# Self-attention of a decoder layer: the product with the values turned around, and the softmax division moved ahead of the transposes

### What does this kernel compute?

```python
B, L, D, H = (32, 64, 512, 32); HD = D // H      # 16
def _L0_attn_ref(x, Wq, bq, Wk, bk, Wv, bv, Wo, bo):
    q = (x @ Wq.T + bq).reshape(b, l, h, hd).transpose(0, 2, 1, 3)
    k = (x @ Wk.T + bk).reshape(b, l, h, hd).transpose(0, 2, 1, 3)
    v = (x @ Wv.T + bv).reshape(b, l, h, hd).transpose(0, 2, 1, 3)
    scores = jnp.einsum('bhqd,bhkd->bhqk', q, k) / math.sqrt(hd)
    scores = jnp.where(jnp.tril(jnp.ones((l, l), bool)), scores, -jnp.inf)
    att = jax.nn.softmax(scores, axis=-1)
    out = jnp.einsum('bhqk,bhkd->bhqd', att, v)
    return out.transpose(0, 2, 1, 3).reshape(b, l, d) @ Wo.T + bo
x = _layernorm(x + _L0_attn_ref(x, ...))
x = _layernorm(x + _L0_xattn_ref(x, ctx_4096, ctx_4096, ...))
x = _layernorm(x + _L0_ffn_ref(x, ...))
```

### What does the change do?

The values become the stationary operand (32 columns: two heads of 16) and the transposed weights the moving one (64 columns), so that the result comes out as rows of features by tokens, in the form that the projection wants. The transposes of the result (`oT` on TensorE) go. The column of ones goes with them: VectorE sums each exponentiated score tile over the keys and takes the reciprocal, and GpSimd multiplies the tile with it before it is transposed. The scores of pairs u = 2, 3 and of the next tile's u = 0 are issued earlier on TensorE, the two halves of `kq` stand together, and ScalarE's exponentials of a pair stand one pair earlier in its order.

```diff
@@ -117,16 +116,15 @@
         kT = sb("kT", [P, DC, TOK])
         wv, woT = kT[:, :, 0:HW], kT[:, :, HW:2 * HW]
         k_diag = sb("k_diag", [P, DC, HC // 2, TOK])
-        v_diag = sb("v_diag", [P, 4, H // 2, 2 * VW])
+        v_diag = sb("v_diag", [P, 4, H // 2, 2 * HD])
         mask = sb("mask", [P, L])
         neg_max = sb("neg_max", [P, 8, HC])
         prob = sb("prob", [P, 8, 512])
         probT = sb("probT", [P, 2, 512])
-        inv_sum = sb("inv_sum", [P, 2, 16])
-        o = sb("o", [P, 2, D])
+        row_sum, inv_sum = sb("row_sum", [P, 8, HC]), sb("inv_sum", [P, 8, HC])
         landed = sb("landed", [P, 2])
-        oT_hi = sb("oT_hi", [P, DC, P], F32R)
-        oT_lo = sb("oT_lo", [P, DC, P], F32R)
+        oT_hi = sb("oT_hi", [P, 2, DC, P], F32R)
+        oT_lo = sb("oT_lo", [P, 2, DC, P], F32R)
 
         w_hi = [sb(f"w_hi{i}", [P, DC, D], F32R) for i in range(3)] + [wo_hi]
         w_lo = [sb(f"w_lo{i}", [P, DC, D], F32R) for i in range(3)] + [wo_lo]
...
@@ -282,13 +279,22 @@
                 pool.tensor_tensor(scores, scores, neg_max[:, s, :].unsqueeze(2).broadcast_to([P, HC, L]),
                                    ALU.add).then_inc(shift_done, 1)
 
+            def divide(t, s):
+                pool.wait_ge(rowinv_done, 8 * t + s + 1)
+                weights = prob[:, s, :].rearrange("p (h k) -> p h k", k=L)
+                pool.tensor_tensor(weights, weights, inv_sum[:, s, :].unsqueeze(2).broadcast_to([P, HC, L]),
+                                   ALU.mult).then_inc(prob_ready, 1)
+
             def attention(t, last):
-                for s in range(8):
-                    shift(t, s)
-                    if s == 1 and not last:
+                for u in range(4):
+                    for s in range(2):
+                        shift(t, 2 * u + s)
+                    for s in range(2):
+                        divide(t, 2 * u + s)
+                    if u == 0 and not last:
                         low_x(t + 1)
                 if last:
-                    pool.wait_ge(shift_done, 8 * NT)
+                    pool.wait_ge(prob_ready, 8 * NT)
                     low_first_pair()
                 residual(t)
 
...
@@ -366,10 +372,9 @@
                 act.activation(probT[:, s % 2, :], T(s), ACT.Copy).then_inc(probT_done, 1)
 
             def oT(t, p):
-                act.wait_ge(oT_done, 2 * t + p + 1)
+                act.wait_ge(av_done, 8 * t + 4 * p + 6)
                 act.wait_ge(proj_done, 2 * t + p + 1)
-                act.activation(oT_hi[:, :, :], T(p).rearrange("p (c t) -> p c t", c=DC), ACT.Copy)\
-                   .then_inc(oThi_ready, 1)
+                act.activation(oT_hi[:, p, :, :], O(p), ACT.Copy).then_inc(oThi_ready, 1)
 
             def last_diagonal(heads):
 
...
@@ -406,14 +411,14 @@
                                    kq_bank(odd)[:, 0:DC * HW].rearrange("p (j c) -> p j c", c=HW),
                                    ACT.Copy, scale=HW ** -0.5).then_inc(cross.wvo_ready, 1)
 
-            def attention(t, first, last):
-                if not first:
-                    oT(t - 1, 1)
+            def attention(t, last):
+                for s in range(2):
+                    exp(t, s)
                 if not last:
                     act.wait_ge(v_done, 2 * t + 2)
                     split_x(t + 1)
                 for s in range(2):
-                    exp(t, s)
+                    exp(t, 2 + s)
                 if not last:
                     act.wait_ge(kdiag_ready, 16 * HC * (t + 1))
                 else:
@@ -421,28 +426,28 @@
                 for u in range(4):
                     for s in range(2):
                         evacuate(t, 2 * u + s)
-                    if last and u == 1:
-                        copy_wvo()
-                    if u < 3:
-                        for s in range(2):
-                            exp(t, 2 * u + 2 + s)
                     if not last:
                         kq(t + 1, u)
-                if last:
-                    exp_k(0, 0)
-                oT(t, 0)
-
-            attention(0, True, False)
+                    elif u == 0:
+                        copy_wvo()
+                    if u < 2:
+                        for s in range(2):
+                            exp(t, 2 * u + 4 + s)
+                    if u == 1:
+                        oT(t, 0)
+                    if last and u in (1, 2):
+                        exp_k(0, u - 1)
+                oT(t, 1)
+
+            attention(0, False)
             for n in range(3):
                 round_cross_operand(n)
             act.wait_ge(cross.ones_ready, 3)
             act.activation(cross.ones_r[:, :], cross.batch_ones[:, :], ACT.Copy).then_inc(cross.ones_rounded, 1)
             with act.Fori(1, NT - 1) as t:
-                attention(t, False, False)
+                attention(t, False)
             early_root()
-            attention(NT - 1, False, True)
-            exp_k(0, 1)
-            oT(NT - 1, 1)
+            attention(NT - 1, True)
 
         def attention_vector(dve, early_variances, early_terms, max_k, first_scores):
             dve.wait_ge(xThi_ready, 1)
...
@@ -493,24 +498,20 @@
                 dve.tensor_reduce(neg_max[:, s, :], prob[:, s, :].rearrange("p (h k) -> p h k", k=L), AX.X,
                                   ALU.max, negate=True).then_inc(max_done, 1)
 
-            def normalise(t, p):
-                dve.wait_ge(av_done, 8 * t + 4 * p + 6)
-                Oh = O[:, :, 0:16 * VW].rearrange("p n (h w) -> p n h w", w=VW)
-                dve.reciprocal(inv_sum[:, :, :], Oh[:, :, :, HD]).then_inc(dve_step, 1)
-                dve.wait_ge(dve_step, 2 * t + p + 1)
-                for n in range(2):
-                    ins = dve.tensor_tensor(
-                        o[:, p, 256 * n:256 * n + 256].rearrange("p (h d) -> p h d", d=HD), Oh[:, n, :, 0:HD],
-                        inv_sum[:, n, :].unsqueeze(2).broadcast_to([P, 16, HD]), ALU.mult)
-                ins.then_inc(o_ready, 1)
+            def row_sums(t, s):
+                dve.wait_ge(exp_done, 8 * t + s + 1)
+                dve.tensor_reduce(row_sum[:, s, :], prob[:, s, :].rearrange("p (h k) -> p h k", k=L), AX.X,
+                                  ALU.add).then_inc(rowsum_done, 1)
+                dve.wait_ge(rowsum_done, 8 * t + s + 1)
+                dve.reciprocal(inv_sum[:, s, :], row_sum[:, s, :]).then_inc(rowinv_done, 1)
 
             def oT(t, p):
                 dve.wait_ge(oThi_ready, 2 * t + p + 1)
-                dve.tensor_tensor(oT_lo[:, :, :], T(p).rearrange("p (c t) -> p c t", c=DC),
-                                  oT_hi[:, :, :].bitcast(F32), ALU.subtract).then_inc(oT_ready, 1)
+                dve.tensor_tensor(oT_lo[:, p, :, :], O(p), oT_hi[:, p, :, :].bitcast(F32), ALU.subtract)\
+                   .then_inc(oT_ready, 1)
 
             def y(t, p):
-                dve.wait_ge(proj_done, 2 * t + p + 2)
+                dve.wait_ge(proj_done, 2 * t + p + 3)
                 dve.wait_ge(xb_ready, t + 1)
                 dve.tensor_tensor(y1[:, bass.ds(2 * t + p, 1), :], proj(t, p).unsqueeze(1), xb[:, p:p + 1, :],
                                   ALU.add).then_inc(y_done, 1)
...
@@ -526,54 +527,58 @@
             def attention(t, first, last, early=False):
                 for s in range(2):
                     masked(t, s)
-                if not first:
-                    oT(t - 1, 1)
                 for s in range(2):
                     row_max(t, s)
                 if not first:
+                    y(t - 1, 0)
+                row_sums(t, 0)
+                if not first:
                     y_stats(t - 1, 0)
+                row_sums(t, 1)
                 v(t, 1)
                 if not last:
                     low_x(t + 1)
                 for u in range(1, 4):
                     for s in range(2):
                         masked(t, 2 * u + s)
+                    if u > 1:
+                        for s in range(2):
+                            row_sums(t, 2 * u - 2 + s)
                     for s in range(2):
                         row_max(t, 2 * u + s)
                     if u == 1 and not first:
                         y(t - 1, 1)
                         y_stats(t - 1, 1)
-                    if u == 2:
-                        normalise(t, 0)
+                if last:
+                    max_k(0, 0)
+                oT(t, 0)
+                for s in range(2):
+                    row_sums(t, 6 + s)
                 if first:
                     low_piece(len(pieces) - 1)
                 if early:
                     early_variances()
                 if last:
-                    max_k(0, 0)
-                normalise(t, 1)
-                oT(t, 0)
+                    max_k(0, 1)
+                    max_k(0, 2)
+                    y(t, 0)
+                oT(t, 1)
                 if not last:
                     v(t + 1, 0)
                     if early:
```

(113 more changed lines are left out.)

### Where does the old version spend its time?

How to read it: one execution, slowest core, us unless ns; L and a number is a source line. 1 busy time by engine, 2 the same in 40 slices (tenths; PEclk the granted TensorE clock), 3 DMA queues, 4 the chain that set the end, 5 groups by cost and what they waited for, 6 DMA issues and landing times.

```text
span 1024.0 us, 23597 instructions
## 1 busy us (share of the span) xinstructions
PE 999.8 (98%) x8276; PEld 745.5 (73%) x8276; DVE 742.8 (73%) x1411; ACT 575.5 (56%) x1185; POOL 453.6 (44%) x429
## 2 busy tenths in 40 slices
PE   7999999999998999999999999998999999999997
PEld 6888988888866666666666666675777777777774
DVE  3664475466679999999999999987585585585633
ACT  5443433443467777777777777777434434434333
POOL 3552333342254555555555555564453453453222
PEclk9999999999999999999999999999999999999999
DMA  8312201211312222222222233210000000000001
GB/s 271 58 44 42 61 20 41 61 32 50 62 43 53 67 67 67 67 67 67 67 67 67 67 75 75 71 27 1 1 1 22 0 20 20 0 20 20 1 21 42
DMA packets 61635, 49.26 MB, mean 48 GB/s; under 512 B 36768, under 2 KB 46752, under 8 KB 61600
## 3 DMA queue, kind: packets, MB, share of 16 engines
q1 hardware_dynamic: 61360, 48.59, 18.4%
q10 hardware_dynamic: 240, 0.20, 0.1%
HBM read 31.99 MB, written 4.19 MB: 35 GB/s over the span
## 4 chain that ended last, share of the span: by engine, by line
PE 92%; DVE 4%; DMA 1%; issue 1%; ACT 1%; SPq 0%; POOL 0%; ACTq 0%; DVEq 0%
PE ps L1768 19%; PE ps L581 17%; PE ps L1310 11%; PE ps L1778 9%; PE ps L1294 6%; PE ps L1284 6%; PE ps L1353 5%; PE ps L1329 5%; PE ps L638 3%; PE ps L615 3%; PE ps L625 3%; PE ps L1343 1%; PE ps L1301 1%; DMA y<-in_wvT 1%; PE ps L647 1%
## 5 line engine op out<-in xcount | busy, mean ns | idle before, releaser
L883 POOL TENSOR_TENSOR e<-e,q_inv 128x512 f32<-128x512 f32 x128 | 130.8, 1043 | 130.5 <-DVE q_inv L1110 130.5
L1530 POOL TENSOR_TENSOR h_lo<-h,h_hi 128x256 f16<-128x256 f32 x112 | 77.3, 692 | 175.6 <-ACT h_hi L1576 174.6
L282 POOL TENSOR_TENSOR prob<-prob,neg_max 128x512 f32<-128x512 f32 x64 | 67.5, 1075 | 178.2 <-DVE neg_max L493 178.0
L1310 PEld LDWEIGHTS ps<-ident,e 128*128 128x128 f32 x1024 | 115.0, 141 | 36.7 <-issue 21.9
L1572 ACT ACTIVATE gate<-ps 128x256 f32<-128x256 f32 x112 | 42.9, 383 | 173.6 <-PE ps L1768 173.5
L1310 PE MATMUL ps<-ident,e 128*128 128x128 f32 x1024 | 136.0, 276 | 2.7 <-DVE qs L1138 1.9
L1681 DVE TENSOR_TENSOR h<-ps,gate 128x256 f32<-128x256 f32 x112 | 45.3, 404 | 100.1 <-ACT gate L1572 100.1
L1768 PE MATMUL ps<-x2T_hi,wg 128*128 128x256 f16 x448 | 103.9, 273 | 1.5 <-DVE x2T_lo L1253 0.7
L1768 PE MATMUL ps<-x2T_hi,wu 128*128 128x256 f16 x448 | 103.9, 273 | 0.0
L1768 PE MATMUL ps<-x2T_lo,wu 128*128 128x256 f16 x448 | 103.9, 273 | 0.0
L1768 PE MATMUL ps<-x2T_lo,wg 128*128 128x256 f16 x448 | 103.9, 273 | 0.0
(11 more groups left out here) (213 smaller groups left out, 2484.5 us busy)
## 6 DMA issues: line engine op xcount, KB each, us to landing
c_raw<-in_ctx SPq DMA_DIRECT2D x32, 256.0 KB, 3.7
x_raw<-y SPq DMA_DIRECT2D x64, 128.0 KB, 2.3
xb<-in_x SPq DMA_DIRECT2D x8, 512.0 KB, 3.3
ctxT<-in_ctxT SPq DMA_DIRECT2D x32, 128.0 KB, 2.4
k_diag<-kT SPq DMA_DIRECT2D x61, 64.0 KB, 2.4
xT<-in_xT SPq DMA_DIRECT2D x7, 512.0 KB, 3.4
out<-result SPq DMA_DIRECT2D x7, 512.0 KB, 2.8
wg<-in_wgT SPq DMA_DIRECT2D x14, 128.0 KB, 2.7
```

Source lines behind the costliest of these rows:

```text
L282: pool.tensor_tensor(scores, scores, neg_max[:, s, :].unsqueeze(2).broadcast_to([P, HC, L]), ALU.add).then_inc(shift_done, 1)
L883: pool.tensor_tensor(es, es, q_inv[:, n, b, :].unsqueeze(2).broadcast_to([P, XH, HW]), ALU.mult)\
L1310: ins = pe.transpose(t_bank(b)[:, P * r:P * r + P], e[:, slot, b, P * r:P * r + P], ident[:, :])
L1530: pool.tensor_tensor(h_lo[:, f, :], h[:, f % 2, :], h_hi[:, f, :], ALU.subtract).then_inc(h_ready, 1)
```

### How fast was the old version?

| | |
|---|---|
| time, median of 3 | 1027.12 us (1026.56 to 1027.46) |
| the profiled execution | 1025.79 us, span 1024.0 us |
| busy share of the span | PE 98%, PEld 73%, DVE 73%, ACT 56%, POOL 44% |
| granted TensorE clock | 0.998 of full speed |
| chain that ended last | PE 92%, DVE 4%, DMA 1%, issue 1%, ACT 1% |

### What was predicted before the run?

TensorE, never idle where the change acts, was taken as the bound. Waits of 3.3 us less 0.88 us saved gave +2.4 us a steady tile; with less at the ends and contiguous projections, about +10 us: 1037 us, range 1019 to 1050.

### Faster or slower?

Change in run time: +2.7%.

The changed kernel took 1053.42 us (1052.51 to 1055.23, four runs) beside 1027.29 us for the kernel before in the same comparison: 26.1 us more. The ratio, as estimated over the executions, is 1.0274 with a 95% interval of 1.0256 to 1.0291; the two medians by themselves give 1.0254, so the kernel is 2.5 to 2.7% slower. The profiled execution has a span of 1053.4 us against 1024.0. That is 29.4 us, some 3 us more than the medians differ by, because the profiled execution of the changed kernel was the longest of its four.

What follows compares the result with a forecast made beforehand.

Steps and rivals of the forecast that it cites:

- The round trip: Attention, per pair of score tiles: subtractions, exponential, row sum, reciprocal, division, 4.6 us plus hand-overs, against about 4.8 us TensorE work.
- The waits in a steady tile: TensorE idle 1.4 us at the third scores; last pairs 1.5 to 2 us late; some 3.3 us a tile.
- TensorE's own work: TensorE in attention: about 35.45 us a tile after the change, 7 us less over eight tiles.
- the back transposes: Result transposes removed from TensorE: 0.44 us twice, 0.88 us a tile saved.
- the value products at their old price: Attention's value products on TensorE: 64 columns a record instead of 34 cost about the same, 32 against 33 ns.
- the first and last tiles have less of it: First and last attention tiles lose less than the steady state's +2.4 us a tile; no separate size given.
- the predicted 2.4 us: Steady attention tile: some 3.3 us of waits less 0.88 us saved, +2.4 us a tile.
- contiguous key projections: Key projections standing together on TensorE give a little time back; no separate size given.

### Why the direction was right and the size was not

The prediction was 1037 us, some 10 us more than before, with a range up to 1050; measured were 1053.4, some 26 more.

**Main cause.** The kernel became 26 us slower because every score tile now has to pass row sum, reciprocal and division, on VectorE and GpSimd, before TensorE may transpose it. The rest of the change is a small gain. With neither row sums nor division the changed kernel took 1020.2 us, 0.6% less than the 1027 of before; with the row sums alone 1029.8, with the division alone 1020.1, with both 1053.4. Neither engine is short of time (in a steady tile of 37.7 us GpSimd is busy 20.1 and VectorE 24.8): what costs is the length of the round trip in program order.

**The round trip.** The prediction named this mechanism: two subtractions, an exponential, a row sum with its reciprocal and a division, 4.6 us plus hand-overs, against 4.8 us of TensorE work per pair of score tiles. In the kernel before, the value products of the last two pairs of a tile start 4.98 us apart (154.88 and 159.86 us on its chain), so the 4.8 were 0.2 us too few, which changes nothing in the argument. The chain of waits of the changed kernel shows it from the second pair of a tile to the third (start us, us, what; L279 subtraction, L367 exponential, L503 row sum, L506 reciprocal, L285 division):

```profile
161.97 0.60 DVE row_sum L503
...
162.60 0.21 DVE inv_sum L506
...
162.88 0.79 POOL prob L285
...
163.88 0.37 POOL prob L285
...
164.88 1.05 POOL prob L279
...
165.96 0.64 ACT prob L367
...
166.63 0.70 DVE row_sum L503
...
167.35 0.21 DVE inv_sum L506
...
167.63 1.00 POOL prob L285
```

From the first division of one pair to that of the next are 4.75 us (162.88 to 167.63), so the sum of the links had the right size. The division of one pair ends at 164.9 us, the subtraction of the next starts on the spot, and the division that waits for it starts at 167.6. GpSimd's queue holds the next pair's subtraction behind this pair's division, and the division waits for a row sum that stands behind other work of VectorE. With either link left out, the sums or the division, TensorE no longer waits at the transposes in a steady tile.

**The waits in a steady tile.** Predicted: 1.4 us at the third scores and 1.5 to 2 us at the last pairs, 3.3 us together. Measured: 1.6 us, then 1.4 and 0.6 us, 3.6 together. Against the kernel with neither sums nor division a steady tile took 3.3 us more (37.68 against 34.38). This step was right.

**TensorE's own work.** The prediction took the back transposes off, 0.88 us a tile, and held the value products at their old price, because elsewhere a record moving 64 columns takes 32 ns. That step was mis-sized: with the values stationary in four groups of 32 columns a pair takes 0.65 us instead of 1.13 in the same view of the timeline, 1.9 us a tile less. TensorE's work per tile fell by 2.2 us, from 36.3 to 34.1, and not by the 2.8 that the two savings make; the transposes of the weights, for one, were busy 4.6 us a tile instead of 4.1. So the steady tile became 1.35 us longer and not 2.4. This error made the forecast for these tiles too high by 1 us each, and so the whole error smaller than the one that follows.

**The ends of the phase.** The step that failed is "the first and last tiles have less of it". Eight tiles at the predicted 2.4 us would be 19.2 us; the prediction took some 9 us off, for smaller losses at the ends and for contiguous key projections, and worked neither out from a row. In fact the ends had more of it: the first tile lost 6.6 us, the second 5.5, and the last one with the start of cross-attention 9.4, 21.5 of the 29.4 us by which the profiled executions differ. The five tiles between lost 8.2, of which 1.5 in one tile where the clock fell. The middle tiles pay for sums and division too, 3.3 us each, but get 1.95 back from the rest of the change (34.38 us with neither, 36.33 before); the second tile and the last stretch get nothing back, as with neither they took 37.5 and 63.4 us, against 36.3 and 59.9 before. What the prediction left out:

- The first tile (tile 0) has no output projection to fill the time in which VectorE and GpSimd work on the first scores. TensorE's waits there:

```profile
PE ps L620 <- DVE prob L491: 6.0, 1, 6.0
PE ps L630 <- POOL prob L285: 3.4, 2, 2.4
```

6.0 us stand ahead of the third scores. It is no question of where those scores stand: with them issued behind the first transposes and the first key projection, the tile took 42.4 us all the same. The 2.4 us at the last transposes are a collision. These are VectorE's split of the output weights, and the durations of GpSimd's divisions in that stretch (count, then shortest/median/longest in ns):

```profile
54.48 2.56 DVE L459 TENSOR_TENSOR wo_lo<-y,wo_hi 128x2048 fp32r<-128x2048 f32 x1
...
L285 POOL TENSOR_TENSOR prob<-prob,inv_sum x2: 1043/2068/3092, 53.9 to 54.9; 128x512 f32<-128x512 f32 x2
```

One division took 3.09 us where 1.04 is usual. It began at 54.9 us, while VectorE's 2.56 us instruction ran, and ended at 58.0, about one usual division behind the end of that instruction at 57.0. The Trainium skill, "SBUF — State Buffer", section "Who interferes with whom", says that a VectorE instruction with two SBUF inputs contends with a GpSimd instruction that reads SBUF; here the trace agrees, with 2 us for one division. The DMA engines were busy too, for 0.73 of the time from 54 to 58 us, but in a later tile two divisions from 212.1 us on took 2.04 us together at a DMA share of 0.70. The collision was seen, not tested by a run of its own.

- In the second tile (tile 1) GpSimd's one-time splits for the cross-attention, 7.6 us, stand in its queue. In the kernel before too the first subtraction of this tile came 0.24 us behind the last split, and TensorE had no wait in the tile. Now the subtraction comes as close behind, and the delay arrives at TensorE, where the wait for masked scores was 4.8 us instead of the 1.6 of a steady tile:

```profile
PE ps L620 <- DVE prob L491: 4.8, 1, 4.8
PE ps L630 <- POOL prob L285: 1.4, 2, 1.0
```

With the splits moved behind tile 1 the tile took 37.7 us instead of 41.8, and the kernel about 4 us less (ratio to the kernel before 1.0233 instead of 1.0274).

- The last tile has no key and query projections of a next tile between its pairs. TensorE's waits from its first scores to the first query-context products:

```profile
PE ps L646 <- ACT probT L372: 4.1, 3, 2.5
PE ps L1284 <- ACT e L958: 2.3, 1, 2.3
PE ps L1310 <- DVE qs L1138: 1.9, 1, 1.9
PE ps L620 <- DVE prob L491: 1.4, 1, 1.4
PE ps L1301 <- DVE q_max L1097: 1.3, 2, 1.1
```

The waits at the value products, at the first key products of cross-attention (L1284) and at the third scores, 7.8 us, were 0.2 us before; the other two rows are the same as before. Of the 9.4 us lost here 3.5 are not the division's: with neither sums nor division this stretch still took 63.4 us against 59.9 before. Which part of the rest of the change costs them is open. That the missing projections make the other waits is read from the program, not tested.

**The clock.** The prediction priced idle time at its length alone, but behind idle stretches the granted clock was lower. Windows of the changed kernel, ahead of and behind the third scores of tile 0 (the clock stands behind POOL's count):

```profile
20.00:36.00 16.00, 8.20 (x57) 5.46 (x56) 10.11 (x20) 5.58 (x8) 5.31 (x5) 0.93 0.54 128
36.00:44.00 8.00, 7.96 (x88) 6.64 (x92) 5.06 (x10) 3.16 (x7) 5.77 (x6) 0.71 0.01 2
```

Behind 6.0 us of idle time the granted clock is 0.71 over 8 us, that is, for part of them the lower of its two levels, 1.2 instead of 2.4 GHz; the scores at 36.03 us took 1.98 us instead of 1.09. Over tile 0 it was 0.88, over tile 1 0.96, and over the last stretch 0.93 instead of 0.97. What this costs depends on where it falls. In one middle tile the clock fell without any longer wait, and the tile took 39.17 us instead of 37.67, 1.5 us more. In tile 0 it cost nothing that shows: with the third scores issued later the clock over the same 8 us was 0.88 instead of 0.71, and the tile took 42.4 us as before. How much of the loss in the last stretch is the clock's is open.

### What carries over to other kernels?

Work that moves from behind a matmul to in front of it must be priced by the round trip it lengthens: sum the links in the program order of each engine, and compare with the matmul work between issue and use, not with the engines' busy shares. Do this sum again for the first, second and last iterations, where filler work is missing and one-time work stands in the same queues; here 21.5 of the 29.4 us between the two profiles were lost there. If the arithmetic must sit there, shorten the chain by one link: the division alone cost nothing and the row sums alone 9.6 us, both together 33.2. And when the order of one engine is changed, change that of its partners with it: with only TensorE put back to its old order the kernel took 1148 us.

### What did the runs show of the hardware that was not expected?

- Float32 matmuls with 32 stationary columns in four column groups start 18 ns apart with 64 moving columns each; with 64 stationary and 34 moving columns they stood 33 ns apart.
- A GpSimd pass of 1.04 us took 3.09 us beside a VectorE instruction of 2.56 us with two inputs of 128x2048 elements, and ended about 1 us behind it.
- In the middle of the phase one tile of five took 39.17 instead of 37.67 us. TensorE's waits in it were those of a steady tile (1.6, 1.4 and 0.6 us), the last three of them 0.6, 1.05 and 0.34 us between 210.9 and 214.2 us; over 214 to 216 us the granted clock was 0.68 and over 216 to 218 us 0.50, with TensorE busy for all of the latter. Why the clock fell just there is open. In the run with the splits moved, all five of these tiles took 37.6 to 37.7 us.
